# A fused cross-attention and feed-forward kernel: loads, key projection and instruction orders rearranged

**Profiler page.** One profiled execution on the slowest core, in us unless ns is written; L12 is line 12 of the kernel. 1 busy time (PEld: TensorE's weight loads), 2 busy tenths in 40 slices (PEclk: granted clock), 3 DMA queues, 4 the chain that ended last, 5 costly groups with the idle time before them and its releaser, 6 DMA issues.

```text
span 87.1 us, 2217 instructions; the slowest of 8 cores (85.2 to 87.1 us)
## 1 busy us (share of the span) xinstructions
PE 78.2 (90%) x707; PEld 66.9 (77%) x707; DVE 56.8 (65%) x128; ACT 48.4 (56%) x94; POOL 30.6 (35%) x41
## 2 busy tenths in 40 slices
PE   1998856999999999699899999999999999999950
PEld 1997745888749998466485667999999999999820
DVE  0376546879999976820139534987635865999980
ACT  4204007682820469779986628499898667373000
POOL 3026305059910079502990996000890000000000
PEclk9999999999999999999999999999999999999999
DMA  0979699899872000000000000000000000000056
GB/s 6 215 182 315 194 310 387 249 276 369 285 281 88 0 8 4 0 0 8 0 0 0 11 0 0 0 0 4 8 0 0 0 0 0 4 8 0 24 217 240
DMA packets 3355, 8.04 MB, mean 92 GB/s; under 512 B 502, under 2 KB 579, under 8 KB 3088
## 3 DMA queue, kind: packets, MB, share of 16 engines
q1 hardware_dynamic: 3344, 7.90, 29.9%
HBM read 6.85 MB, written 1.05 MB: 91 GB/s over the span
## 4 chain that ended last, share of the span: by engine, by line
PE 72%; DMA 10%; issue 5%; ACT 4%; SPq 3%; DVE 1%; ACTq 0%; DVEq 0%
DMA wq<-in_Wq 10%; PE bank L253 8%; PE bank L413 4%; PE quad L413 4%; PE bank L394 3%; PE bank L398 3%; PE bank L395 3%; PE bank L229 3%; PE bank L260 3%; PE quad L422 2%; ACT w L605 2%; PE bank L422 2%; PE bank L371 2%; PE bank L263 2%; PE bank L267 2%
## 5 line engine op out<-in xcount | busy, mean ns | idle before, releaser
L899 DVE TENSOR_TENSOR ql<-wv,qh 128x512 fp32r<-128x512 f32 x16 | 11.2, 700 | 3.4 <-ACT qh L652 2.7
L645 ACT ACTIVATE wv<-bank,vec 128x256 f32<-128x256 f32 x22 | 9.2, 472 | 4.2 <-DVE ql L899 3.0
L605 ACT ACTIVATE w<-quad 77x1024 f32<-77x1024 f32 x8 | 7.7, 1016 | 1.6 <-PE quad L317 1.5
L253 PE MATMUL bank<-xt,wq 128*128 128x256 f32 x32 | 7.6, 382 | 0.7 <-ACT xt L583 0.7
L195 PE MATMUL bank<-ident 128*128 128x128 f32 x36 | 6.3, 339 | 1.9 <-POOL ident L1053 1.9
L600 ACT ACTIVATE qh<-bank,vec 128x256 fp32r<-128x256 f32 x8 | 3.8, 472 | 6.9 <-PE bank L267 5.3
L195 PEld LDWEIGHTS bank<-ident 128*128 128x128 f32 x36 | 5.9, 250 | 2.0 <-issue 1.9
L1105 POOL TENSOR_TENSOR wqs<-u,wqs 128x512 fp32r<-128x512 f32 x4 | 5.1, 1276 | 6.6 <-ACT wqs L636 6.6
L253 PEld LDWEIGHTS bank<-xt,wq 128*128 128x128 f32 x32 | 5.9, 190 | 2.0 <-issue 1.3
L1091 POOL TENSOR_TENSOR wqs<-wq,wqs 128x512 fp32r<-128x512 f32 x4 | 5.3, 1322 | 3.7 <-ACT wqs L596 3.7
L394 PE MATMUL bank<-mid,v1s 128*128 128x256 f32 x22 | 6.4, 293 | 0.1
(11 more groups left out here) (162 smaller groups left out, 215.1 us busy)
## 6 DMA issues: line engine op xcount, KB each, us to landing
xs<-in_x SPq DMA_DIRECT2D x4, 256.0 KB, 6.7
wq<-in_Wq SPq DMA_DIRECT2D x4, 256.0 KB, 9.0
v<-in_V SPq DMA_DIRECT2D x1, 1024.0 KB, 15.3
u<-in_U SPq DMA_DIRECT2D x1, 1024.0 KB, 17.2
out<-xs SPq DMA_DIRECT2D x4, 256.0 KB, 2.1
wk<-in_Wk SPq DMA_DIRECT2D x3, 256.0 KB, 5.1
wv<-in_Wv SPq DMA_DIRECT2D x1, 768.0 KB, 11.0
u<-in_U SPq DMA_DIRECT2D x1, 256.0 KB, 12.9
```

The costliest lines, as they stand in the source:

```text
L253: mm = pe.matmul(o[:, 0:TH], wq[:, g, P * c:P * (c + 1)], xt[:, c, 0:TH], start=(i == 0), stop=(i == DC - 1))
L605: act.activation(w[:, half, J * g:J * (g + 1), :], quad[0:N, :, TH * (g % 2):TH * (g % 2 + 1)], ACT.Exp).then_inc(exp_done, 1)
L645: act.activation(h[:, n % 2, TH * i:TH * (i + 1)], h_bank[n % RING][:, TH * i:TH * (i + 1)], ACT.Gelu_apprx_tanh, bias=col["b1"][:, f:f + ...
L899: dve.tensor_tensor(hs[1][:, n % HOLD, :], h[:, n % 2, :], hs[0][:, n % HOLD, :], ALU.subtract).then_inc(h_lo, 1)
```

**Starting point.**

- median of 3 runs: 90.71 us
- the three runs: 91.41, 90.71, 88.10 us
- the profiled execution: 88.62 us
- span of its slowest core, profiled here: 87.1 us (cores: 85.2 to 87.1)
- PE busy: 78.2 us (90%)
- PE weight load busy: 66.9 us (77%)
- DVE, ACT, POOL busy: 56.8, 48.4, 30.6 us
- input and output moved: 8.04 MB

**Computes.**

```python
def layernorm(x):                      # eps 1e-5, over the last axis
    m, v = mean(x), var(x)
    return (x - m) / sqrt(v + eps)

# x (2, 2048, 512), ctx (2, 77, 384), all float32; 16 heads of 32
xn  = layernorm(layernorm(x)) * norm_g + norm_b
xfn = layernorm(ctx) * tnorm_g + tnorm_b
q = xn @ Wq + bq                       # 512 -> 512
k = xfn @ Wk + bk                      # 384 -> 512
v = xfn @ Wv + bv
w = softmax(q k^T / sqrt(32))          # over the 77 context rows
x = x + w v
h = gelu(layernorm(x) @ U1 @ V1 + b1)  # 512 -> 128 -> 2048
out = x + h @ U2 @ V2 + b2             # 2048 -> 128 -> 512
```

**Modification.** Nothing that the kernel computes changes; every engine gets the same instructions but for the number of `warm_up` calls and a wait or two. SP issues the first two tiles of x, the vectors and `wq` groups 0 and 1 ahead of the context, then `wq` 2 and 3, and the chunks of `wk` behind them. On PE the context transpose comes after `project_q(0, 0)`, `keys(0..2)` after `project_q(0, 1)`, and the first `max_pass` after `project_q(0, 2)` and `turn(2)`. `ctx_bank` and `key_bank` move from banks 5 and 4 to 3 and 2, which takes two waits out of `turn`, and both `turned` get a wait for the vectors. In the rest of the kernel calls are exchanged with neighbours on PE, ACT, DVE and POOL; of those hunks the ones behind the first half's maxima are left out here. The diff, cut:

```diff
--- before.py
+++ after.py
@@ -108,7 +108,7 @@
         quad = stack.enter_context(nc.psum_tensor("quad", [P, J, 512], F32))
         high = [stack.enter_context(nc.psum_tensor(f"bank{i}", [P, 512], F32))[:] for i in range(J, 8)]
         bank = [quad[:, i, :] for i in range(J)] + high
-        ctx_bank, key_bank, val_bank, mean_bank = bank[5], bank[4], bank[6], bank[5]
+        ctx_bank, key_bank, val_bank, mean_bank = bank[3], bank[2], bank[6], bank[5]
         turn_bank = [bank[0:2], bank[4:6]]
         q_bank = [[bank[6], bank[7], bank[6], bank[7]], [bank[7], bank[6], bank[7], bank[6]]]
         max_bank = [bank[0:4], [bank[4], bank[5], bank[4], bank[5]]]
@@ -165,14 +165,16 @@
 
         @block.sync
         def _(sp):
-            sp.dma_start(c_raw[:], ctx).then_inc(ctx_in, DMA)
             for t in range(2):
                 sp.dma_start(xs[:, t, :], x[P * t:P * (t + 1), :]).then_inc(x_in[t], DMA)
             sp.dma_start(vec[:], vecs).then_inc(vec_in, DMA)
+            for g in range(2):
+                sp.dma_start(wq[:, g, :], Wq[g]).then_inc(wq_in[g], DMA)
+            sp.dma_start(c_raw[:], ctx).then_inc(ctx_in, DMA)
+            for g in range(2, G):
+                sp.dma_start(wq[:, g, :], Wq[g]).then_inc(wq_in[g], DMA)
             for c in range(LC):
                 sp.dma_start(wk[:, c, :], Wk[:, c, :]).then_inc(wk_in[c], DMA)
-            for g in range(G):
-                sp.dma_start(wq[:, g, :], Wq[g]).then_inc(wq_in[g], DMA)
             for t in range(2, TT):
                 sp.dma_start(xs[:, t, :], x[P * t:P * (t + 1), :]).then_inc(x_in[t], DMA)
             sp.dma_start(wv[:], Wv).then_inc(wv_in, DMA)
@@ -203,9 +205,6 @@
             def turn(t):
                 half, i = divmod(t, 2)
                 pe.wait_ge(norm_done, t + 1)
-                if t == 2:
-                    pe.wait_ge(ct_done, LC)
-                    pe.wait_ge(kf_done, 1)
                 for c in range(DC):
                     o = turn_bank[half][c // 2]
                     at = TH * (c % 2) + P * i
@@ -435,41 +434,41 @@
 
             warm_up(10)
             warm_up(1)
-            turn_context()
+            warm_up(1)
+            warm_up(1)
+            turn(0)
+            warm_up(1)
+            warm_up(1)
+            turn(1)
             warm_up(1)
             warm_up(1)
             warm_up(1)
-            warm_up(1)
-            warm_up(1)
+            project_q(0, 0)
+            turn_context()
+            project_q(0, 1)
             keys(0)
-            warm_up(1)
             keys(1)
-            turn(0)
-            turn(1)
             keys(2)
-            project_q(0, 0)
-            warm_up(1)
-            project_q(0, 1)
+            project_q(0, 2)
+            turn(2)
             max_pass(0, 0, 0)
-            project_q(0, 2)
             max_pass(0, 0, 1)
-            turn(2)
             max_pass(0, 1, 0)
+            turn(3)
             max_pass(0, 1, 1)
+            project_q(0, 3)
             max_pass(0, 2, 0)
-            turn(3)
             values(0)
-            project_q(0, 3)
             max_pass(0, 2, 1)
             values(1)
+            max_pass(0, 3, 0)
+            max_pass(0, 3, 1)
             values(2)
-            max_pass(0, 3, 0)
+            project_q(1, 0)
             mean_u1()
-            max_pass(0, 3, 1)
-            project_q(1, 0)
+            turn_max(0)
             project_q(1, 1)
             max_pass(1, 0, 0)
-            turn_max(0)
             max_pass(1, 0, 1)
             project_q(1, 2)
             max_pass(1, 1, 0)
...
@@ -578,6 +577,7 @@
                                ACT.Copy).then_inc(kbd_act, 1)
 
             def turned():
+                act.wait_ge(vec_in, DMA)
                 act.wait_ge(xt_full, 3)
                 for c in range(2):
                     act.activation(xt[:, c, half_cols(0)], turn_bank[0][0][:, TH * c:TH * (c + 1)], ACT.Identity,
@@ -652,69 +652,69 @@
                 act.activation(hs[0][:, pair % HOLD, :], h[:, pair % 2, :], ACT.Copy).then_inc(h_hi_act, 1)
 
             exp_table()
-            context()
             query_weight_hi(0)
             turned()
+            query(0, 0)
+            query_weight_hi(1)
+            context()
+            query(0, 1)
             key_block(2)
-            query(0, 0)
             key_block(3)
-            query_weight_hi(1)
-            query_weight_hi(2)
-            query_weight_hi(3)
-            query(0, 1)
             query(0, 2)
             turned_hi(0)
             turned_hi(1)
+            query_weight_hi(2)
             turned_hi(2)
             turned_hi(3)
             query(0, 3)
             query(1, 0)
+            weight2_hi(0)
             query(1, 1)
-            weight2_hi(0)
-            weight2_hi(1)
+            weight_hi(0)
...
@@ -801,6 +801,7 @@
                                   ALU.mult).then_inc(norm_done, 1)
 
             def turned(half):
+                dve.wait_ge(vec_in, DMA)
                 dve.wait_ge(xt_full, 4 * half + 4)
                 for c in range(2, DC):
                     dve.tensor_scalar(xt[:, c, half_cols(half)], turn_bank[half][1][:, TH * (c - 2):TH * (c - 1)],
@@ -916,58 +917,58 @@
                 dve.wait_ge(out_full, t + 1)
                 dve.tensor_tensor(xo[:, t, :], out_bank[t][:], x1b[:, t, :], ALU.add).then_inc(out_sum, 1)
 
+            stats1(0)
+            aggregate1(0)
+            variance1(0)
+            stats1(1)
+            aggregate1(1)
+            normalise(0)
+            variance1(1)
+            normalise(1)
             context_stats()
             context_variance()
             context_eps()
-            stats1(0)
+            turned(0)
             context_normalise()
-            aggregate1(0)
-            stats1(1)
-            variance1(0)
+            query_lo(0, 0)
+            stats1(2)
+            aggregate1(2)
             key_bias()
-            normalise(0)
-            aggregate1(1)
-            variance1(1)
-            normalise(1)
-            turned(0)
-            keys_out()
-            keys_hi()
-            key_block(0)
-            stats1(2)
-            key_block(1)
-            aggregate1(2)
-            query_lo(0, 0)
             variance1(2)
             stats1(3)
             aggregate1(3)
             normalise(2)
+            keys_out()
             variance1(3)
-            select_sums()
+            keys_hi()
             query_lo(0, 1)
-            reduce_max(0, 0, 0)
+            key_block(0)
+            key_block(1)
             normalise(3)
             query_lo(0, 2)
+            reduce_max(0, 0, 0)
             reduce_max(0, 0, 1)
             reduce_max(0, 1, 0)
             turned(1)
+            turned_low(0)
+            reduce_max(0, 1, 1)
             u1_sums()
-            turned_low(0)
+            reduce_max(0, 2, 0)
             turned_low(1)
-            reduce_max(0, 1, 1)
-            reduce_max(0, 2, 0)
             query_lo(0, 3)
+            reduce_max(0, 2, 1)
             tokens_lo()
-            values_out()
-            reduce_max(0, 2, 1)
-            u1_centred()
             reduce_max(0, 3, 0)
             reduce_max(0, 3, 1)
...
@@ -1112,32 +1113,32 @@
 
             constants()
             identity()
-            context_rstd()
             rstd1(0)
             clear_keys()
             rstd1(1)
-            query_weight_lo(0)
+            context_rstd()
             rstd1(2)
             clear_maxima()
             rstd1(3)
             ones_columns()
+            query_weight_lo(0)
             query_weight_lo(1)
             keys_lo()
             query_weight_lo(2)
             selector()
+            query_weight_lo(3)
+            weight3_lo()
+            weight_lo(0)
...
```

More of the change, by code:

```diff
@@ L493, in _ @@
             weights_values(1, 1)
+            weights_values(1, 2)
             turn_back(0)
             turn_back(1)
-            weights_values(1, 2)
             weights_values(1, 3)
@@ L512, in _ @@
             down2_lo(0, 1)
+            down1(1)
+            spread_rstd(1)
             down2_hi(0, 2)
@@ L515, in _ @@
             down2_hi(0, 3)
+            down2_lo(0, 3)
             hidden(0, 6)
-            down2_lo(0, 3)
             hidden(0, 7)
-            down1(1)
-            spread_rstd(1)
             down2_hi(0, 4)
@@ L523, in _ @@
             down2_hi(0, 5)
-            down2_lo(0, 5)
-            down2_hi(0, 6)
             hidden(1, 0)
             hidden(1, 1)
+            down2_lo(0, 5)
+            hidden(1, 2)
+            down2_hi(0, 6)
             down2_lo(0, 6)
-            hidden(1, 2)
+            down2_hi(1, 0)
+            hidden(1, 3)
             down2_hi(0, 7)
-            hidden(1, 3)
-            hidden(1, 4)
-            down2_hi(1, 0)
             down2_lo(0, 7)
             down2_lo(1, 0)
-            hidden(1, 5)
             down2_hi(1, 1)
+            hidden(1, 4)
             down2_lo(1, 1)
-            hidden(1, 6)
             down2_hi(1, 2)
             down2_lo(1, 2)
```

(94 more changed lines are left out.)

**Estimate beforehand.** PE was taken to bound the kernel from 14.29 us on. An earlier start (-4.1), moved work (+3.5) and the tail (-0.3) gave about -0.9 us: 88.6 us profiled to 87.7 predicted, range 86.0 to 90.2.

**Outcome.** Change in run time: +5.1%.

| | before | changed |
|---|---|---|
| timed runs, us | 91.41, 90.71, 88.10, 87.42 | 92.51, 92.61, 94.25, 92.75 |
| median, us | 89.41 | 92.68 |
| profiled execution, us | 88.62 | 92.51 |
| spans of its cores, us | 85.2 to 87.1 | 90.0 to 90.9 |
| PE, DVE, POOL busy on the slowest core, us | 78.2, 56.8, 30.6 | 79.9, 59.6, 29.9 |

The changed kernel is slower: ratio 1.0512, 95% interval 1.0445 to 1.058. Executions in which the cores of a die had a lower clock throughout are left out of it; five of the six experiments had too few others for a ratio, so the experiments are compared inside the profiled execution, by the median over all eight cores, or over the six and the four with the full clock in the last two.

What follows compares the result with a forecast made beforehand.

Steps and rivals of the forecast that it cites:

- `wq` off the path and the first projection at about 10.2 us: Start-up: wq, issued earlier, lands at about 7.5 us; x then holds the first projection, starting at about 10.2 us.
- 4.1 us earlier than before, as one load, `wq`, holds the projection: Start-up: the wq load, landing at 13.0 us, held the first projection to 14.29 us; freeing it wins 4.1 us.
- The keys cost 3.5 us with the context transposes: PE's dense stretch: three key chunks (3.3 us) and context transposes (0.4) move in, less a 0.2 warm-up: +3.5 us.
- the forecast's own sum: Earlier first projection against key and context work moved into PE's dense stretch: -4.1 + 3.5 = -0.6 us.
- The same PE work stays behind it, so about -0.9 us reaches the end.: After the front: PE's remaining work is unchanged, so the whole gain of about 0.9 us reaches the end.
- The reordered tail gives another 0.3 us: Tail, where ACT's weight rounding stands between exponentials: the new order saves another 0.3 us.
- The strongest way to the other side: First maxima: late wk and context delay keys, PE idles 2 to 3 us, about 90.5 us; slower by over 2%: 0.10.

Runs made afterwards that it cites:

- the last two: Changed kernel with POOL's wait, plus either the earlier tail (PE's end 84.31 us) or keys taken from a loaded wk chunk (84.95 us).

**Why the prediction was wrong.**

The forecast was 0.9 us faster; the kernel is 5% slower. The largest single cause of the miss is a collision of two engines, POOL and DVE, which the forecast didn't look for. The change puts two POOL steps, `query_weight_lo(0)` and `(1)` (the low parts of the query weights), behind the last of the token powers, so that they run just when DVE writes the key blocks, which the first maxima need, and normalises the last tile. One key block took 1.38 us instead of 0.31, the normalisation 1.39 instead of 0.54, and PE, which waits for both, was busy for 1.9 to 2.0 us of the four from 18 to 22 us. With nothing but a wait added that puts POOL's two steps behind the normalisation, the end of PE's work, on the median core, came from 87.25 back to 85.03 us; it was at 82.40 before the change. That is 2.2 of the 4.85 us lost. The rest is the difference between the kernel with this wait and the kernel before: the first projection starts 2.7 us earlier, but the stretch from it to the second half's first projection grows by 3.4 us, mostly the keys and context transposes moved into it (2.80 and 0.36 us); 1.2 us go between there and the first scores; 0.7 us go in the reordered tail behind them. That is -2.7 + 3.4 + 1.2 + 0.7 = 2.6, and 4.85 with POOL's 2.2. Against the forecast's -0.9 the miss is 5.7 us: 2.2 for the collision, 1.4 for a head start of 2.7 instead of 4.1, 1.2 just ahead of the scores, for which only part of the waits was traced, 1.0 for a tail that loses 0.7 instead of winning 0.3, less 0.1 on the moved work.

Point by point:

- *`wq` off the path and the first projection at about 10.2 us.* Nearly right: 10.59 us on the slowest core, which the forecast's numbers are of, 10.13 on the median. Inside it the two normalisations were put at 0.55 us each; the first took 1.21, beside POOL, as it had taken 1.25 before the change, and smaller errors made up for part of it.
- *4.1 us earlier than before, as one load, `wq`, holds the projection.* Mis-sized: 2.7 us. The 14.29 us was the slowest core's, where `wq` landed at 13 us. The eight cores of the same execution started at 12.09 to 14.29 us, median 12.83, and only on two of them is `wq` in the chain of waits ahead of the projection. On four others the chain runs over an early load (it names the vectors, landed at 6.5 to 7.2 us; the second tile of x came about then too), then DVE's normalisations and the third chunk of the keys, as on this one (start us, us, what):

```profile
2.40 4.78 DMA vec<-in_vecs
```

  On the remaining two it is PE's own work, the third chunk of the keys last, and no load, as on this one:

```profile
11.40 0.85 PE bank L220 x8
```

- *The keys cost 3.5 us with the context transposes.* The right term, slightly too large: back to back they took 2.80 us, the transposes 0.36, less 0.2 for a warm-up: 3.0 us. With the true head start of 2.7 us and these 3.0 the forecast's own sum would have been about zero.
- *"The same PE work stays behind it, so about -0.9 us reaches the end."* This is the step that failed: it put the new waits of PE, and what POOL does to DVE's steps, at nothing. The work was the same but PE no longer did it without a stop. From 20 to 30 us PE was busy for 8.5 to 8.7 of the 10 us on the five cores that kept the full clock, 10.00 before, and DVE for 9.97 to 10.00 (9.4 to 9.9 before). The forecast took each engine's steps at their lengths before and never asked what would now run at the same time on POOL, though the trace before had the price: the first tile's normalisation at 1.25 us instead of 0.55 beside POOL's clearing of `kbd`.
- *The reordered tail gives another 0.3 us.* Wrong in sign. It cost 0.7 to 1.2 us: four kernels with the earlier tail took 51.9 to 52.1 us from the scores to the end, four with the changed tail 52.8 to 53.1. In it, again, a DVE step that reads two tiles, the second residual, fell beside a POOL step and took 1.31 us, where the first had taken 0.78.
- *The strongest way to the other side: keys late, 2 to 3 us of PE idle, 90.5 us.* Half right. The idle came, about 2 us, and at the place that it named; moved late in the kernel before, the third key chunk alone does cost 2.9 us (1.0 of them work, up to 0.4 a normalisation that again fell beside POOL). But in the changed kernel most of the idle was POOL's: with the keys taken from a loaded tile instead of the projection, and POOL out of the way, the first scores came only 0.06 to 0.24 us earlier. Its price was also too low, because the head start was smaller than assumed.

The collision fits the Trainium skill, SBUF — State Buffer, section "Who interferes with whom": VectorE and GpSimd share a port pair; casts and `tensor_scalar` in their two-port modes, and VectorE steps with two SBUF inputs against GpSimd steps that read SBUF, wait for each other for a whole instruction, while `tensor_reduce` doesn't contend. The traces agree: the cast of a key block and the `tensor_scalar` of the normalisation were stretched by 1.1 and 0.85 us beside a POOL step of 1.28 us, the two-input residual by 0.5, and the maxima's reductions kept 0.4 to 0.5 us each throughout.

**What to carry to other kernels.**

Before reordering one engine's list, lay the two engines that can block each other side by side: a POOL step of 1.3 us that "runs in idle time" is not free if DVE's next step is one that PE waits for; one wait on POOL gave back 2.2 us here. Look for such pairs in the trace before the change, where the same step on the same shapes has two lengths (0.55 and 1.25 us here). Take a start-up time from all cores, not from the slowest one: the head start that carried this forecast was 1.4 us smaller on the median core. And work moved out of an idle stretch into a full one must be paid by what is won ahead of it, which here was 2.7 us against 3.0.

**What the runs showed that was not expected.**

The start of the first projection spread over 2.2 us between the cores of one execution before (12.09 to 14.29), and up to 3.4 us in the kernel with the keys late (12.21 to 15.62); in the five kernels with the changed load order it spread over 0.5 to 0.9 us (9.93 to 10.59 in the changed kernel). The new front thus took away a source of slow cores, although the kernel as a whole lost.

PE's clock fell to half in the changed kernel with no gap on PE longer than 1.5 us, behind microseconds with PE busy 0.38, 0.19 and 0.47 us, and on three of eight cores with nearly the same timeline. With the wait on POOL that shortened PE's stop it fell on none of them. Where that happened `project_q(1, 0)` started 1.0 us later and PE ended only about 0.3 us later; that DVE was the one to wait for there, busy for 9.6 to 10.0 us of the 10 from 20 to 30 us on all cores, would explain it, but no run isolates it.
